# Two layers of attention and MLP on one core: other orders between attention 0 and MLP 0, and h rounded by GpSimd from block 4 on

## What was changed

The orders of all four engines between the scans and the MLP's loop are rewritten, and xhat of block 0 is made during the scans. In the loop x, xhat and h run one block further ahead. TensorE's `down` and VectorE's `residual` move: `down` stands behind both pairs of gate and up, and the residual of block j-2 behind `divided(j)`. The quantities of the quantisation of h and the turned hq get two homes each. From block 4 on GpSimd rounds h, in four operations, after VectorE has rounded hidden of block j-3. The core of the diff:

```diff
-        hqT, junk = within(GG, 0, BLK), within(GG, BLK, BLK)
+        hqTs, junk = (within(GG, 0, BLK), within(GG, 5 * BLK, BLK)), within(GG, BLK, BLK)
...
-        quant_h = Quantise({"am": small(0, nh), "sc": small(nh, nh), "inv": small(2 * nh, nh),
-                            "xn": within(GG, 2 * BLK, BLK), "ex": within(GG, 3 * BLK, BLK)}, BLK, hq)
+        ON_POOL_FROM = 4
+        own = 3 * (nh + nq)
+        quant_hs = (Quantise({"am": small(0, nh), "sc": small(nh, nh), "inv": small(2 * nh, nh),
+                              "xn": within(GG, 2 * BLK, BLK), "ex": within(GG, 3 * BLK, BLK)}, BLK, hq),
+                    Quantise({"am": small(own, nh), "sc": small(own + nh, nh), "inv": small(own + 2 * nh, nh),
+                              "xn": within(GG, 4 * BLK, BLK), "ex": within(WW, 3 * BLK, BLK)}, BLK, hq))
...
+                def h_rounded(j):
+                    quant_h = quant_hs[j % 2]
+                    pool.wait_ge(f_habs, j + 1)
+                    pool.wait_ge(f_hidq, j - 2)
+                    pool.tensor_scalar(quant_h.ex, quant_h.ex, LEAST, None, ALU.max).then_inc(f_hleast, 1)
+                    pool.wait_ge(f_hleast, j - ON_POOL_FROM + 1)
+                    pool.tensor_tensor(quant_h.xn, quant_h.xn, quant_h.ex, ALU.add).then_inc(f_hadd, 1)
+                    pool.wait_ge(f_hadd, j + 1)
+                    pool.tensor_tensor(quant_h.xn, quant_h.xn, quant_h.ex, ALU.subtract).then_inc(f_hsub, 1)
+                    pool.wait_ge(f_hsub, j + 1)
+                    pool.wait_ge(f_hqt, j)
+                    pool.tensor_tensor(quant_h.by_block(quant_h.out), quant_h.by_block(quant_h.xn), quant_h.over(quant_h.sc),
+                                       ALU.mult).then_inc(f_hq, 1)
...
+                        if j == NB - 1:
+                            tail_gate(j - 2)
+                    if q == 2 and 2 <= j < NB - 1:
                         tail_gate(j - 2)
                     if q == 3 and j >= 1:
                         newton_error(j - 1)
-                norm_rstd(0)
+                    if g == NG - NQ - 2:
+                        norm_rstd(0)
+                norm_rstd(1)
                 read(NG - 2)
                 newton_error(NB - 2)
-                norm_rstd(1)
                 read(NG - 1)
                 newton_step(NB - 2)
                 tail_norm(NB - 2)
@@ -813,8 +835,12 @@
                 newton_step(NB - 1)
                 tail_norm(NB - 1)
                 tail_gate(NB - 1)
-                for j in range(4, NB):
-                    norm_rstd(j)
+                norm_rstd(4)
+                norm_rstd(5)
+                for j in range(ON_POOL_FROM, NB):
+                    h_rounded(j)
+                    if j + 2 < NB:
+                        norm_rstd(j + 2)
...
+                    if g == NG - NQ:
+                        pe.wait_ge(f_xhat, 1)
...
+                    if g == NG - NQ - 3:
+                        turn_x(0)
                     if g == NG - 3:
-                        turn_x(0)
-                    if g == NG - 2:
                         turn_xhat(0)
                         turn_x(1)
                 turn_h(0)
                 gather(NG - 2)
                 turn_xhat(1)
+                turn_x(2)
+                turn_h(1)
                 tail_turn(NB - 1)
                 gather(NG - 1)
                 turn_hq(0)
-                turn_h(1)
                 gate_up(0, 0)
-                turn_x(2)
-                gate_up(0, 1)
                 tail_variance(NB - 1)
                 turn_xhat(2)
+                turn_x(3)
+                gate_up(0, 1)
                 turn_hq(1)
                 turn_h(2)
-                turn_x(3)
-                for j in range(NB + 1):
+                gate_up(1, 0)
+                tail_out(NB - 2)
+                turn_xhat(3)
+                turn_hq(2)
+                gate_up(1, 1)
+                tail_out(NB - 1)
+                turn_h(3)
+                turn_x(4)
+                turn_hidden(0)
+                gate_up(2, 0)
+                turn_xhat(4)
+                turn_hq(3)
+                gate_up(2, 1)
+                turn_h(4)
+                turn_x(5)
+                down(0)
+                turn_hidden(1)
+                turn_xhat(5)
+                turn_h(5)
+                turn_x(6)
+                for j in range(2, NB + 1):
                     if j + 1 < NB:
                         gate_up(j + 1, 0)
-                    if j:
-                        down(j - 1)
-                    else:
-                        tail_out(NB - 2)
-                    if j + 3 < NB:
-                        turn_xhat(j + 3)
                     if j + 2 < NB:
                         turn_hq(j + 2)
+                    if j + 4 < NB:
+                        turn_xhat(j + 4)
                     if j + 1 < NB:
                         gate_up(j + 1, 1)
-                    if j == 0:
-                        tail_out(NB - 1)
-                    if j + 3 < NB:
-                        turn_h(j + 3)
                     if j + 4 < NB:
-                        turn_x(j + 4)
+                        turn_h(j + 4)
+                    down(j - 1)
+                    if j + 5 < NB:
+                        turn_x(j + 5)
                     if j < NB:
                         turn_hidden(j)
...
+                    if j >= ON_POOL_FROM + 2:
+                        dve.wait_ge(f_hq, j - 1)
...
                 h_divided(0)
+                tail_residual(NB - 3)
                 h_rounded(0)
-                tail_residual(NB - 3)
                 h_divided(1)
                 h_rounded(1)
                 hidden(0, 0)
                 hidden(0, 1)
                 largest(0)
                 h_divided(2)
-                for j in range(NB + 1):
+                divided(0)
+                h_rounded(2)
+                hidden(1, 0)
+                rounded(0)
+                tail_residual(NB - 2)
+                hidden(1, 1)
+                largest(1)
+                h_divided(3)
+                divided(1)
+                h_rounded(3)
+                tail_residual(NB - 1)
+                hidden(2, 0)
+                rounded(1)
+                h_divided(4)
+                hidden(2, 1)
+                largest(2)
+                h_divided(5)
+                for j in range(2, NB + 1):
                     if j < NB:
                         divided(j)
-                    if j + 2 < NB:
-                        h_rounded(j + 2)
-                    if j == 1:
-                        tail_residual(NB - 1)
+                    residual(j - 2)
                     if j + 1 < NB:
                         hidden(j + 1, 0)
                     if j < NB:
                         rounded(j)
-                    if j == 0:
-                        tail_residual(NB - 2)
                     if j + 1 < NB:
                         hidden(j + 1, 1)
-                    if j:
-                        residual(j - 1)
-                    if j + 1 < NB:
                         largest(j + 1)
-                    if j + 3 < NB:
-                        h_divided(j + 3)
+                    if j + 4 < NB:
+                        h_divided(j + 4)
+                residual(NB - 1)
...
+                    if g == NG - NQ - 2:
+                        squares(0)
+                    if g == NG - NQ - 1:
+                        normalise(0)
                     if q == 3 and j >= 1:
                         guess(j - 1)
                         factor(j - 1)
-                squares(0)
-                normalise(0)
-                guess(NB - 2)
                 modulate(0)
                 squares(1)
+                guess(NB - 2)
+                normalise(1)
                 factor(NB - 2)
-                act.preload_act_table(ACT.Silu)
                 magnitude_h(0)
-                normalise(1)
                 modulate(1)
+                squares(2)
                 keep_x(NB - 1)
                 copy_hq(0)
                 keep_sum(NB - 1)
+                act.preload_act_table(ACT.Silu)
                 magnitude_h(1)
                 silu(0, 0)
-                squares(2)
                 weight(NB - 2)
                 normalise(2)
+                modulate(2)
+                squares(3)
                 silu(0, 1)
-                modulate(2)
                 copy_hq(1)
                 act.preload_act_table_set("natural_log_exp_and_others")
                 guess(NB - 1)
                 act.preload_act_table(ACT.Silu)
-                squares(3)
                 magnitude_h(2)
+                magnitude(0)
+                factor(NB - 1)
+                silu(1, 0)
                 normalise(3)
-                factor(NB - 1)
-                for j in range(NB + 1):
+                modulate(3)
+                weight(NB - 1)
+                silu(1, 1)
+                copy_hq(2)
+                squares(4)
+                copy_hidden(0)
+                magnitude_h(3)
```

(61 more changed lines are left out.)

## The program it belongs to

```python
def fp4_quant_dequant(x):
    xb = x.reshape(shape[:-1] + (shape[-1] // BLOCK, BLOCK))          # BLOCK = 16
    scale = jnp.max(jnp.abs(xb), axis=-1, keepdims=True) / 6.0
    scale = jnp.maximum(scale, jnp.float32(1e-12))
    xn = xb / scale
    idx = jnp.searchsorted(_MID, jnp.abs(xn))
    q = _GRID[idx] * jnp.sign(xn) * scale
...
    gate = fp4_linear(x, w_gate)                                      # fp4_linear quantises x and w
    y = fp4_linear(x, w_up)
    h = jax.nn.silu(gate) * y                                         # "hidden" in the kernel, 352 wide
    return fp4_linear(h, w_down)
...
x = x + ga * _L0_attn_ref(h, ...)
h = _layernorm(x, axis=-1) * (1 + cb) + sb
x = x + gb * _L0_ffn_ref(h, L0_ffn_w_gate, L0_ffn_w_up, L0_ffn_w_down)
```

## The kernel as it stood

| | us |
|---|---|
| time, median of 3 runs | 770.08 (769.26 to 770.24) |
| the profiled execution's own time | 771.75 |
| its span | 770.0 |
| TensorE busy (PE) | 583.6 (76%) |
| VectorE busy (DVE) | 583.0 (76%) |
| ScalarE busy (ACT) | 334.7 (43%) |
| GpSimd busy (POOL) | 290.6 (38%) |
| first and last scan of the attention (start) | 122.7 and 241.4 |
| last operation of the MLP part on VectorE (start) | 406.0 |

### Profiler output for the unedited kernel

One profiled execution on the slowest core, in us unless ns is written; L12 is line 12 of the kernel. 1 busy time (PEld: TensorE's weight loads), 2 busy tenths in 40 slices (PEclk: granted clock), 3 DMA queues, 4 the chain that ended last, 5 costly groups with the idle time before them and its releaser, 6 DMA issues. The chain is left out here.

```text
span 770.0 us, 9494 instructions
## 1 busy us (share of the span) xinstructions
PE 583.6 (76%) x2437; PEld 369.7 (48%) x2438; DVE 583.0 (76%) x1024; ACT 334.7 (43%) x736; POOL 290.6 (38%) x265
## 2 busy tenths in 40 slices
PE   3377676998998657877756899986787994999950
PEld 3122223554554334544433344432673663999950
DVE  7489966999997569899865999994788452655535
ACT  2245552344545474554323455542453212555530
POOL 5144334699987231010001100100323771666640
PEclk9999996999999889999977999997556996999985
DMA  6195006434441000000006448000100112323217
GB/s 163 55 175 88 12 0 210 131 97 121 123 135 57 0 2 0 1 1 1 0 1 201 146 131 259 0 0 27 43 13 1 52 52 66 102 73 102 74 38 218
DMA packets 69934, 57.26 MB, mean 74 GB/s; under 512 B 7328, under 2 KB 59008, under 8 KB 69888
## 3 DMA queue, kind: packets, MB, share of 16 engines
q1 hardware_dynamic: 50480, 43.02, 19.1%
q10 hardware_dynamic: 16336, 7.39, 5.3%
q0 software_dynamic: 3072, 6.31, 2.5%
HBM read 38.83 MB, written 14.73 MB: 70 GB/s over the span
## 5 line engine op out<-in xcount | busy, mean ns | idle before, releaser
L2017 POOL DMA_INDIRECT routed_rows_dram<-s_o,s_token x64 | 61.3, 958 | 47.2 <-issue 29.3
L1018 DVE TENSOR_TENSOR_SCAN s_state<-arena,psum 128x1024 f32<-128x1024 f32 x32 | 73.1, 2284 | 0.8
L169 POOL TENSOR_TENSOR s_n_rstd<-s_n_ve,s_n_half 128x4 f32<-128x4 f32 x24 | 25.9, 1078 | 116.3 <-DVE s_n_ve L165 116.3
L1930 PE MATMUL psum<-s_xT,s_w 128*128 128x128 f32 x512 | 69.6, 280 | 0.1
L849 PE MATMUL psum<-s_prod,centre 128*128 128x512 f32 x128 | 65.4, 636 | 0.1
L1930 PEld LDWEIGHTS psum<-s_xT,s_w 128*128 128x128 f32 x512 | 63.9, 196 | 0.5 <-DVE s_w L1992 0.5
L765 POOL TENSOR_TENSOR s_prod<-s_rs,s_state 128x1024 f32<-128x1024 f32 x24 | 56.9, 2370 | 16.2 <-DVE s_state L1018 15.1
L1406 PE MATMUL psum<-s_us,w_bc 128*128 128x512 f32 x128 | 59.0, 608 | 2.1 <-ACT s_th L1526 2.1
L623 PE MATMUL psum<-s_mixed,w 128*128 128x512 f32 x80 | 44.7, 693 | 16.1 <-DVE s_mixed L539 16.1
L827 PE MATMUL psum<-s_upper,pick 128*128 128x512 f32 x80 | 40.3, 504 | 14.6 <-DVE s_state L1018 8.1
L1992 DVE COPY s_w<-arena 128x512 f32 x64 | 27.4, 428 | 28.9 <-issue 27.5
(11 more groups left out here) (246 smaller groups left out, 1421.0 us busy)
## 6 DMA issues: line engine op xcount, KB each, us to landing
s_rs<-r_rows_dram SPq DMA_DIRECT2D x48, 256.0 KB, 3.6
s_xt<-sorted_rows_dram SPq DMA_DIRECT2D x8, 516.0 KB, 4.0
arena<-L_ffn_routed_gate_w_dram SPq DMA_DIRECT2D x8, 512.0 KB, 3.7
arena<-n_L_ffn_routed_up_w_dram SPq DMA_DIRECT2D x8, 512.0 KB, 4.6
arena<-L_ffn_routed_down_w_dram SPq DMA_DIRECT2D x16, 256.0 KB, 5.3
s_xs<-X SPq DMA_DIRECT2D x12, 256.0 KB, 2.4
sorted_rows_dram<-empty ACTq DMA_DIRECT2D x1, 2128.5 KB, 28.4
s_x<-in_L_attn_x_dram SPq DMA_DIRECT2D x8, 256.0 KB, 3.1
```

The costliest lines, as they stand in the source:

```text
L1018: dve.tensor_tensor_scan(flat(st[:, g % 3]), flat(decay[:, g // NQ % 2]), flat(V[g % 2]), 0.0, ALU.mult, ALU.add).then_inc(s_st, 1)
L1930: mm = pe.matmul(GU[n % 4][:, c * P:(c + 1) * P], w[:, n % 2, c * P:(c + 1) * P], xT[:, n % 2, :], start=True, stop=True)
L2017: pool.indirect_dma_start(routed_rows, bass.IndirectOffsetOnAxis(ap=token[:, g % 2, n % GROUP:n % GROUP + 1], axis=0), o[:, n % RING, :], ...
```

## Measured

Run time went down by 1.3%.

The changed kernel takes 758.91 us (755.86 to 765.77 in 4 runs) against 769.81 us before: the ratio is 0.9865 with a 95% interval of 0.9817 to 0.9913. The profiled execution took 760.11 us, its span is 758.3 us.

A forecast was written before the change was run, and what follows sets the result against it. VectorE was taken to bound the MLP part, by waits while the pipeline fills, then by being full at 15.4 us a block. Gains of 9 + 5 + 2 = 16 us gave 754 us, range 744 to 764.

The forecast's parts named there:

- The filling: From scans' end, 242 to 312 us: VectorE's waits of about 25 us shrink, gaining 9 to 10 us, counted as 9.
- the waits of 5.58 and 5.88 us for turning h: VectorE's two longest waits while the pipeline fills, for TensorE to turn h; both should shrink to about 1 us.
- xhat of block 0 first among the causes: Filling: making xhat of block 0 during the scans, with x, xhat and h further ahead, shrinks the two longest waits.
- The new wait: Before the loop VectorE divides h of block 5, normalised late on ScalarE: some 4 us, already taken off the filling's sum.
- The loop: Steady part: three roundings of 0.69 us per block leave VectorE, 8 us for four blocks, of which 5 us count.
- let 3 us be lost: Loop, not all gained: PSUM bank cycle of 11 to 12 us, ScalarE's magnitude behind a copy, few GpSimd collisions.
- the rival that the prediction named: Loop: GpSimd's rounding (some 5 us) delays rstd and silu, collides with VectorE; 17 us blocks, 776 us; slower overall: chance 0.06.
- The end: End of the MLP: the residual covers the wait for the magnitude, gaining 2 us.
- the prediction's own three terms: MLP part: filling 9, steady loop 5 and end 2 us, together 16 us.

## Review

### Why the prediction held in its total and not in its parts

The stretch, below, is the part from the end of the attention's last scan to the end of the MLP's last residual, 163.2 us before and 152.2 us after. The lead is how much earlier than in the kernel before an operation starts, counted from the end of the last scan.

**The main cause.** The filling orders and TensorE's `down` behind both pairs of gate and up make the gain, together. These two, with the moved residual, in the otherwise old kernel took 755.93 us against 770.99 (15 us less); the whole change, on the same chip, 761.23 us. The orders alone gave 4.0 us, down and residual alone 7.1 us by the medians (the profiled execution of that kernel, its slowest, shows 3.4 us in the stretch). They help each other, because in the old place `down` of block 0 holds up the second pair of gate and up of block 2: with the new filling alone it waited 3.19 us and ran 5.49 us ahead of that pair, and the lead fell from 8.3 to 5.4 us; with both edits the lead at that pair is 9.8 us. `down` and the residual were not moved one by one.

The rest of the change costs about what it gives. With VectorE rounding every h and the same kind of filling and moves, the loop that runs a block deeper took 767.2 us (stretch 159.8 us) and the old loop 755.93 us (150.7 us); GpSimd's rounding brings the deeper loop back to 758.91 and 761.23 us in two sets of runs (152.2 and 151.3 us).

**The filling: 9 us forecast, a new wait already taken off, and 7.6 us found, by another way.** The prediction let the waits of 5.58 and 5.88 us for turning h shrink to about 1 us each. They became 2.03 us and none, and the lead is 9.6 us at the first pair of block 2; behind the new wait, at the first pair of block 3, it is 7.6 us. The prediction put xhat of block 0 first among the causes, and this step failed: made early by itself it took 770.57 us against 771.0, no change. VectorE started on h 2.5 us earlier, but its rounding now met GpSimd's attention tail (1.64 instead of 0.69 us an operation), and the next h was waited for 6.23 us, since TensorE turned it only behind the attention's own tail, where it waited 4.07 us for VectorE. In the new order the second h (`turn_h(1)`) stands ahead of that tail. That this place is what counts is read from the orders; no run moves it alone.

**down was left out.** The prediction gave TensorE's moved `down` no term. That is the largest omission: by the medians it is worth 7.1 us alone (with the residual), where the sum was 16.

**The new wait: some 4 us forecast, 4.59 us measured.** It was rightly seen: before the loop VectorE waits for h of block 5. The lead falls from 10.4 us before this wait to 7.6 us at the first pair of block 3, although VectorE is spared the three roundings of block 4 in this part.

**The loop: 5 us forecast, 0.4 us found.** The forecast took three roundings per block off VectorE, 8 us in all, and let 3 us be lost. Between block 3's first pair and block 7's last the lead went from 7.6 to 8.0 us. The busy times of just this part, of the kernel before and then of the changed one (window and its length, then PE, PEld, DVE, ACT, POOL, clock, DMA share, GB/s; DVE is VectorE):

```profile
321.45:386.86 65.41, 46.65 (x196) 29.73 (x196) 61.99 (x70) 29.29 (x62) 2.40 (x4) 0.97 0.00 1
```

```profile
313.78:378.84 65.06, 49.35 (x186) 29.47 (x186) 56.89 (x57) 26.36 (x48) 19.06 (x14) 0.95 0.00 1
```

VectorE does 13 operations less here, the roundings of three blocks and one division of h that now comes ahead of this part; it is busy for 5.1 us less and idle for 4.8 us more. Its waits there for ScalarE rose from one, in the kernel before,

```profile
381.20 0.89 DVE L1056 TENSOR_TENSOR arena<-psum,arena 128x704 f32<-128x704 f32 x1 [2.15 <-ACT arena L1212]
```

to 0.79, 2.32, 0.79, 0.92, 0.96, 0.96 and 0.30 us, 7.0 in all. The longest of them is the rival that the prediction named: GpSimd's rounding delays the next rstd and so ScalarE's silu, in every block, for 17 us a block and 776 us in all. GpSimd's timeline of the changed kernel, then ScalarE's:

```profile
320.57 1.49 POOL L764 TENSOR_SCALAR arena<-arena 128x512 f32<-128x512 f32 x1 [8.71 <-DVE arena L237]
...
326.04 1.45 POOL L756 TENSOR_SCALAR s_ss<-s_ss 128x4 f32<-128x4 f32 x1
327.57 1.04 POOL L758 TENSOR_TENSOR s_nrstd<-s_ss,s_half 128x4 f32<-128x4 f32 x1
```

```profile
328.65 1.14 ACT L1250 ACTIVATE arena<-psum,s_nrstd 128x128 f32<-128x128 f32 x4 [2.55 <-POOL s_nrstd L758]
329.66 0.77 ACT L1273 ACTIVATE arena<-psum 128x704 f32<-128x704 f32 x1
```

The rounding starts at 320.57, the rstd behind it is ready at 328.6, ScalarE idles 2.55 us for it, and silu (L1273) comes after. That round, from the first pair of block 3 to that of block 4, took 16.8 us; the next three took 15.3, 13.3 and 13.6 us, where the kernel before took 15.4, 15.4, 15.4 and 13.6. It happened in one round and could in two at most, since only the rstds of blocks 6 and 7 stand behind a rounding; so 776 us was far off. In the changed loop the rounding on GpSimd still pays: put back on VectorE it took 767.2 us. But the loop that needs it, a block deeper, costs what it pays: with the old loop the stretch was 150.7 us, with the new one 151.3 and 152.2 us in two executions.

**The end: 2 us forecast, 3.1 us found, for a second reason.** The residual ahead of the last rounding cut the wait for the magnitude from 1.44 to 0.66 us. The rest is TensorE's last turn of hidden and last `down`. Before, and then after:

```profile
399.12 2.82 PE L936 MATMUL psum<-ident,arena 128*128 128x128 f32 x12 [5.61 <-DVE arena L237]
401.74 4.23 PE L946 MATMUL psum<-arena,d 128*128 128x512 f32 x6
```

```profile
384.85 5.49 PE L976 MATMUL psum<-arena,d 128*128 128x512 f32 x6 [3.48 <-DVE X L1130]
390.45 1.62 PE L966 MATMUL psum<-ident,arena 128*128 128x128 f32 x12
392.04 2.82 PE L976 MATMUL psum<-arena,d 128*128 128x512 f32 x6
```

After, TensorE goes from one `down` straight into the turn, and turn and `down` take 4.41 us from first start to last end instead of 6.85. The difference goes with TensorE's clock: over the two operations the granted clock is 0.97 of full speed after and 0.59 before, where TensorE had just been idle for 5.61 us. The moved down and residual alone, with the same end of the program, took 2.82 and 4.40 us for them in its profile, at 0.58; with the new filling as well they took 1.53 and 2.81 us, at 1.00. So the order makes this possible and does not ensure it.

**The sum.** 16 us were forecast and 10.9 measured. By the prediction's own three terms the stretch gave 7.6, 0.4 and 3.1 us for 9, 5 and 2. 754 us is 4.9 us low, and the measured time lies inside the range of 744 to 764 us, but with a loop that gave 5 us less than forecast and with the main cause unnamed. That is luck in part: the filling orders alone, without the `down` that the sum left out, gave 4.0 us.

**What stays open.** The whole change's runs scatter from 755.6 to 765.8 us, those of the kernel before from 769.3 to 773.6. Of its two profiled executions the faster had 0.910 and the slower 0.899 as mean granted clock, but the 4.3 us between their spans lie only for 0.9 us in the stretch of the change. Whether the deeper loop with GpSimd's rounding is truly slower than the old loop with the same filling and moves (761.23 against 755.93 us by the medians) or as fast (755.83 and 755.93 us in the profiled executions) is not settled; nothing shows it faster.

### What to carry to other kernels

When several engines with fixed orders fill a pipeline, look for the instruction that waits for something unrelated and stands ahead of the chain (here `down`, ahead of the next gate and up); moving it may be worth more than an engine's saved work, and it decides whether a lead won earlier survives. Taking operations from a full engine pays only as far as the next engine's order follows: count the waits that come back in the same round. A head start for the first block by itself is worth nothing if the second block's wait ends with something else.

### What the runs showed of the hardware

VectorE and GpSimd stretch each other's operations, also very short ones. The changed kernel's GpSimd and VectorE, at the same moment:

```profile
340.24 1.26 POOL L768 TENSOR_TENSOR arena<-arena 128x512 f32<-128x512 f32 x1
```

```profile
340.25 1.29 DVE L219 TENSOR_SCALAR arena<-arena 128x32 f32<-128x32 f32 x1
341.58 0.35 DVE L221 RECIPROCAL arena<-arena 128x32 f32<-128x32 f32 x1
```

VectorE's operation on 32 columns, 0.18 us elsewhere, started 0.01 us after GpSimd's and ended 0.04 us after it. The Trainium skill's page "SBUF — State Buffer", section "Who interferes with whom", says that the two engines share a port pair, and that between GpSimd and a VectorE operation in a two-port mode whoever issues first has the pair for the whole instruction; the trace agrees, with 1.29 against 0.18 us. It goes the other way too: beside a VectorE division of 1.75 us, GpSimd's operation on 4 columns took 1.45 us instead of 0.19. In the changed loop the four VectorE operations stretched beside a rounding (1.75, 1.29, 0.40 and 1.99 us) cost some 1.8 us in all.

TensorE's two levels of clock show in single operations: a row of gate and up products took 0.76 us where the granted clock was 1.00 (331.00 to 333.10 us in the kernel with VectorE's rounding put back) and 1.38 us where it was 0.50 (336.90 to 339.30 us there). A pair of token tiles has four such rows, so one that runs low throughout takes some 2.4 us longer. From block 3 on no pair of the kernel before has rows of 1.38 us, two of the changed kernel have them (the second behind a wait of 3.27 us for VectorE), and five of the kernel with VectorE's rounding put back, in one of which TensorE had waited 1.32 us for VectorE and 0.73 us more just before. That these waits make the clock fall was not tried.
